# Keys through DRAM, chunked first weights, fewer sign instructions and a written-out order in a causal attention kernel

**Profiler page.** One profiled execution on the slowest core, in us unless ns is written; L12 is line 12 of the kernel. 1 busy time (PEld: TensorE's weight loads), 2 busy tenths in 40 slices (PEclk: granted clock), 3 DMA queues, 4 the chain that ended last, 5 costly groups with the idle time before them and its releaser, 6 DMA issues.

```text
span 361.0 us, 6441 instructions
## 1 busy us (share of the span) xinstructions
PE 336.4 (93%) x2048; PEld 153.7 (43%) x2048; DVE 265.1 (73%) x756; ACT 202.2 (56%) x282; POOL 77.6 (21%) x127
## 2 busy tenths in 40 slices
PE   1999998996999999999999999999999999999973
PEld 0555756553344453444434343333334333434331
DVE  1799989788447988989897998888988968310016
ACT  3563524028456566356466475666657577989710
POOL 3014432022223123212202002203030040321411
PEclk9999996996589999999999999999999999999998
DMA  7703055002203222202200200402104010000003
GB/s 258 251 29 116 3 92 83 6 12 110 45 2 56 44 50 47 49 2 47 45 1 5 44 5 0 87 22 65 42 31 77 2 62 2 5 1 2 0 2 116
DMA packets 11919, 17.32 MB, mean 48 GB/s; under 512 B 2352, under 2 KB 4144, under 8 KB 11888
## 3 DMA queue, kind: packets, MB, share of 16 engines
q1 hardware_dynamic: 10544, 16.26, 19.1%
q10 hardware_dynamic: 1344, 0.66, 0.6%
HBM read 8.26 MB, written 2.36 MB: 29 GB/s over the span
## 4 chain that ended last, share of the span: by engine, by line
PE 79%; DVE 8%; issue 5%; DMA 3%; ACT 2%; SPq 1%; POOL 1%; POOLq 0%; DVEq 0%; ACTq 0%
PE bank L951 19%; PE bank L935 16%; PE bank L916 12%; PE bank L968 9%; PE bank L884 9%; PE bank L995 6%; DMA w_qkv<-L_attn_Wv 2%; PE bank L959 2%; DVE bank L784 2%; PE bank L905 2%; DVE m_neg L779 1%; PE bank L983 1%; DVE shift L718 1%; DMA qst<-q_high 1%; SPq L532 1%
## 5 line engine op out<-in xcount | busy, mean ns | idle before, releaser
L678 ACT ACTIVATE probs<-bank 128x1024 f32<-128x1024 f32 (+2 forms) x160 | 147.1, 940 | 78.9 <-PE bank L935 78.5
L784 DVE CUSTOM_DVE_ANT_0 bank<-bank,causal 128x128 f32<-128x128 f32 (+3 forms) x256 | 118.5, 521 | 31.2 <-PE bank L916 30.7
L779 DVE TENSOR_REDUCE m_neg<-bank 128x2 f32<-128x1024 f32 x64 | 77.2, 1222 | 10.7 <-PE bank L916 10.3
L951 PE MATMUL bank<-probs,v_all 128*32 128x512 f32 (+3 forms) x768 | 81.5, 509 | 0.1
L935 PE MATMUL bank<-qst,kst 50*128 50x512 f32 (+3 forms) x384 | 73.5, 420 | 2.9 <-DVE m_neg L779 1.4
L607 POOL TENSOR_SCALAR_AFFINE_SELECT probs<-probs 128x512 f32<-128x512 f32 x64 | 40.6, 637 | 134.1 <-ACT probs L678 133.7
L935 PEld LDWEIGHTS bank<-qst,kst 50*128 50x128 f32 x384 | 34.4, 190 | 80.5 <-issue 79.7
L916 PE MATMUL bank<-kst,qst 48*128 48x512 f32 (+3 forms) x384 | 65.3, 385 | 2.9 <-ACT kst L669 1.2
L884 PE MATMUL bank<-w_qkv,xnT 128*128 128x256 f32 (+1 forms) x128 | 49.1, 518 | 1.8 <-DMA w_qkv<-L_attn_Wv 1.8
L916 PEld LDWEIGHTS bank<-kst,qst 48*128 48x128 f32 x384 | 35.7, 192 | 29.4 <-issue 25.9
L968 PE MATMUL bank<-w_linT,xnT 128*128 128x512 f32 x64 | 36.5, 661 | 0.0
(11 more groups left out here) (63 smaller groups left out, 217.4 us busy)
## 6 DMA issues: line engine op xcount, KB each, us to landing
x_ring<-L_attn_x SPq DMA_DIRECT2D x16, 256.0 KB, 3.1
qst<-q_high SPq DMA_DIRECT2D x64, 64.0 KB, 2.3
qst<-q_low SPq DMA_DIRECT2D x32, 64.0 KB, 2.3
out<-x_ring SPq DMA_DIRECT2D x8, 256.0 KB, 2.1
w_qkv<-L_attn_Wq SPq DMA_DIRECT2D x1, 1024.0 KB, 7.2
probs<-L_ffn_weight SPq DMA_DIRECT2D x1, 1024.0 KB, 10.5
w_qkv<-L_attn_Wo SPq DMA_DIRECT2D x1, 1024.0 KB, 5.1
qst<-m_home SPq DMA_DIRECT2D x32, 8.0 KB
```

The costliest lines, as they stand in the source:

```text
L678: act.activation(to, pair_view(b, p, w), ACT.Exp, scale=SM_SCALE).then_inc(exp_done, 1)
L779: dve.tensor_reduce(to, pair_view(b, p, w), AX.X, ALU.max, negate=True).then_inc(max_taken, 1)
L784: last = dve.tensor_tensor_reduce(scores, scores, causal[:, W - w:W], -1.0, -LOWEST, ALU.add, ALU.min, accum_out=to[:, i, r:r + 1])
L951: last = pe.matmul(bank[j * 2 * HD:(j + 1) * 2 * HD, ACC_BANK, W - w:W], v_all[:, g, kt, :], probs[:, r % PROBS, j, W - w:W], start=(kt == ...
```

**Timings so far.**

- time, median of 3 runs (range): 364.98 us (363.89 to 365.09)
- the profiled execution's time, and its span: 363.1 us, 361.0 us
- busy: TensorE (PE), VectorE (DVE), ScalarE (ACT), GpSimd (POOL): 336.4, 265.1, 202.2, 77.6 us
- shares of the chain that ended last: PE, DVE, issue, DMA: 79%, 8%, 5%, 3%

**Task.**

```python
def ternary_quantize_groupwise(w):                   # groups of 128 along the input
    g = w.reshape(out_f, num_groups, 128)
    scale = jnp.maximum(jnp.mean(jnp.abs(g), axis=-1, keepdims=True), 1e-8)
    w_norm = g / scale
    q = jnp.where(w_norm > 0.5, 1.0, jnp.where(w_norm < -0.5, -1.0, 0.0))
    return (q * scale).reshape(out_f, in_f)

xn = _layernorm(x)                                   # x: 1 x 1024 x 512
q, k, v = xn @ Wq, xn @ Wk, xn @ Wv                  # 32 heads of q, 8 of k and v, 16 wide
q, k = _apply_rope(q, cos, sin), _apply_rope(k, cos, sin)
scores = causal(einsum('bhqd,bhkd->bhqk', q, repeat(k, 4)) / 4)
s = softmax(scores) @ repeat(v, 4) @ Wo
g = _silu(xn @ ternary_quantize_groupwise(weight).T)
return x + s * g
```

**Modification.** The keys are turned like the queries, by one transpose of 128x128 for each tile into the bank for small work; ScalarE writes the high part, VectorE the low part. For each half of the keys two DMAs store the parts to DRAM, and, when these have landed, six DMAs load them into the stacked places of `kst`; the two rows of ones in each half of the partitions come through DRAM too. The weights of q, k and v are loaded in four chunks of 128 rows each, with a semaphore for each chunk, and the projection goes chunk by chunk. The signs of the gate's weight are taken in two VectorE instructions for each of four chunks; GpSimd subtracts them and multiplies by the scale. The row maxima are turned with the 32 columns as the transposed operand and a plain identity. The scheduler and its costs are taken out; the order of each engine's steps, and the banks, are written as strings of letters and digits.

```diff
-def all_steps():
...
-def plan():
...
-ORDERS, HOMES, PLANNED = plan()
+LETTERS = {
+    "PE": {"x": "x_turn", "p": "project", "q": "q_turn", "k": "k_turn", "w": "w_turn", "M": "max",
+           "S": "score", "V": "value", "r": "rows", "b": "back", "l": "linear", "m": "merge", "o": "out"},
...
+ORDER = {
+    "PE": "xpppppppxppppxpppqppppxxppxppxppkppxqppppkppqpppkppwppxppqpppkpppqppppqpppppkMMMpqMpMMpkpppkMMMMrqk"
...
+    "SP": "fffflklllsslsklslslsxxwlssllslslxxssllssoooxxolssxxoooo",
+}
+UNIT = ("0210212012121210120120120211021021020101201201120210201202101202120102020210210121012012012012010120"
...
+def in_order():
+    orders = {}
+    for engine, kinds in sequences().items():
+        ahead = {kind: iter(x) for kind, x in kinds.items()}
+        orders[engine] = [(kind, *next(ahead[kind])) for kind in map(LETTERS[engine].get, ORDER[engine])]
...
-            sp.dma_start(w_qkv[:, :, 0:D], wq.rearrange("(c p) n -> p c n", p=P)).then_inc(wqkv_in, 16)
+            for c in range(DC):
+                sp.dma_start(w_qkv[:, c, 0:D], wq[c * P:(c + 1) * P, :]).then_inc(wqkv_in[c], 16)
...
+            sp.wait_ge(made, 2)
+            sp.dma_start(ones_home, drained[:, 0:P]).then_inc(ones_stored, 16)
+            sp.wait_ge(ones_stored, 16)
+            for r in range(2):
+                to = kst[r * ROW + KD:r * ROW + KS, :, :].bitcast(F32).rearrange("p g t -> p (g t)")
+                sp.dma_start(to, ones_home.rearrange("(i a) n -> i (a n)", i=2)).then_inc(ones_in, 16)
+            def k_load(i):
+                sp.wait_ge(k_low_done, SPAN * (i + 1))
+                for part, tile in enumerate((k_high, k_low)):
+                    sp.dma_start(k_home[i, part], tile[:, :].bitcast(F32)).then_inc(k_stored, 16)
+                sp.wait_ge(k_stored, 32 * (i + 1))
+                for r in range(2):
+                    for slot, part in enumerate((0, 0, 1)):
+                        to = kst[r * ROW + slot * HD:r * ROW + (slot + 1) * HD, :, i * W:(i + 1) * W].bitcast(F32)
+                        sp.dma_start(to, k_home[i, part].rearrange("(g d) t -> d g t", d=HD)).then_inc(k_in[i], 16)
...
             def quantise(c):
-                pool.wait_ge(signs_done, NQ * (c + 1))
-                pool.tensor_tensor(w_lin[:, c, :], w_pos, w_neg, ALU.subtract).then_inc(quant_done, 1)
+                pool.wait_ge(signs_done, c + 1)
+                pool.tensor_tensor(w_pos[:, c, :], w_pos[:, c, :], w_neg[:, c, :], ALU.subtract).then_inc(sign_done, 1)
+                pool.wait_ge(sign_done, c + 1)
+                pool.tensor_tensor(by_block(w_lin, c), by_block(w_pos, c), over_blocks(q_scale, c), ALU.mult).then_inc(quant_done, 1)
...
-            for w, lo, hi in ((wk, D, QK), (wv, QK, QKV)):
-                act.dma_start(w_qkv[:, :, lo:hi], w.rearrange("(c p) n -> p c n", p=P)).then_inc(wqkv_in, 16)
+            for c in range(DC):
+                for w, lo, hi in ((wk, D, QK), (wv, QK, QKV)):
+                    act.dma_start(w_qkv[:, c, lo:hi], w[c * P:(c + 1) * P, :]).then_inc(wqkv_in[c], 16)
...
-            def k_split(t):
...
             def k_out(t):
                 act.wait_ge(k_turned, t + 1)
-                at = unit_banks("k_turn", t) * W
-                src = banks_flat[:, at:at + NG * P]
-                act.activation(kst[:, :, t * P:(t + 1) * P], by_chunk(src), ACT.Copy).then_inc(k_placed, 1)
+                if t >= SPAN:
+                    act.wait_ge(k_stored, 32)
+                act.activation(k_high[:, t % SPAN * P:(t % SPAN + 1) * P], bank[:, MISC_BANK, 0:P],
+                               ACT.Copy).then_inc(k_high_done, 1)
...
-            def signs(c, i):
+            def signs(c):
...
+                dve.tensor_tensor(by_block(w_pos, c), by_block(w_lin, c), over_blocks(q_above, c), ALU.is_gt)
+                dve.tensor_tensor(by_block(w_neg, c), by_block(w_lin, c), over_blocks(q_below, c),
+                                  ALU.is_lt).then_inc(signs_done, 1)
...
             def k_rest(t):
...
+                dve.tensor_tensor(k_low[:, tile], bank[:, MISC_BANK, 0:P], k_high[:, tile],
+                                  ALU.subtract).then_inc(k_low_done, 1)
...
             def project(t, i):
...
-                c, b = i % DC, unit_banks("project", t, 0)
-                lo, hi, dst = ((0, D, b), (D, QKV, b + 1))[i // DC]
+                c, b = i // 2, unit_banks("project", t, 0)
+                if t == 0 and i % 2 == 0:
+                    pe.wait_ge(wqkv_in[c], 48)
+                lo, hi, dst = ((0, D, b), (D, QKV, b + 1))[i % 2]
...
             def k_turn(t):
...
-                for g in range(NG):
-                    at = unit_banks("k_turn", t) * W + g * P
-                    both = k_parts[:, g, :, :].rearrange("p r n -> p (r n)")
-                    last = pe.matmul(banks_flat[:, at:at + P], both, ident_r[:, :], start=True, stop=True)
-                last.then_inc(k_turned, 1)
+                pe.wait_ge(roped_done, t + 1)
+                misc_free("k_turn", t)
+                pe.transpose(bank[:, MISC_BANK, 0:P], roped[:, t % 2, D:QK], ident[:, :]).then_inc(k_turned, 1)
...
             def score_for_max(n, s, p, h):
...
-                pe.wait_ge(k_placed, SPAN * (h + 1))
+                pe.wait_ge(k_in[h], 96)
...
-                pe.matmul(bank[0:SPAN * HG * 2, MISC_BANK, 0:P], parts, ident_r[:, :], start=True,
-                          stop=True).then_inc(row_turned, 1)
+                pe.transpose(bank[0:SPAN * HG * 2, MISC_BANK, 0:P], parts.bitcast(F32), ident[:, :]).then_inc(row_turned, 1)
```

More of the change, by code:

```diff
@@ L100, in blocks_needed @@
     return max(need) + 1
[L107 to L139, removed]
-def all_steps():
[L144 to L218, removed]
-    add("SP", "w_fetch", (), 0.5, [("PE", "project", NT - 1, 2 * DC - 1)])
-    for k, (t, lo, hi) in enumerate(PARTS):
-        if k < SPAN:
-            add("SP", "x_again", (t,), 0.5, [("ACT", "normalise", NT - 1)])
-        elif k < TAIL:
-            add("SP", "x_again", (t,), 0.5, [("SP", "write", FULL_TILES[t % SPAN])])
-        if k < SPAN or k >= TAIL:
-            add("SP", "write", (t,), 0.5, [("POOL" if k < TAIL else "DVE", "add", k)])
-        misc = "misc" if k < TAIL else None
-        copied = [("ACT", "merge", k - 2)] if k >= TAIL + 2 else []
-        add("PE", "merge", (k,), 0.107 * (hi - lo), [("DVE", "back", blocks_needed(k) - 1)] + copied, misc, [("ACT", "merge", k)])
-        used = [("PE", "out", k - 2, PARTS[k - 2][2] - 1)] if k >= 2 else []
-        add("ACT", "merge", (k,), 0.6, [("PE", "merge", k)] + used)
-        for c in range(lo, hi):
-            add("PE", "out", (k, c), 0.854, [("ACT", "merge", k), ("SP", "w_fetch")], misc if c == lo else None, [("DVE", "finish", k)])
-        adder = "POOL" if k < TAIL else "DVE"
-        old = [("POOL" if k - 2 < TAIL else "DVE", "add", k - 2)] if k >= 2 else []
-        add("DVE", "finish", (k,), 0.7, [("PE", "out", k, hi - 1)] + old)
-        again = [("SP", "x_again", t)] + [("POOL", "add", TAIL - 1)] * (k >= TAIL)
-        add(adder, "add", (k,), 1.3 if k < TAIL else 0.7, [("DVE", "finish", k)] + again)
-    return steps
@@ L242, in plan @@
-def plan():
-    steps = all_steps()
-    ahead = {e: {kind: list(reversed(x)) for kind, x in kinds.items()} for e, kinds in steps.items()}
-    reading = {kind: {x[0]: x[1] for x in steps[e][kind]} for kind, e in FED.items()}
-    orders = {e: [] for e in steps}
-    until = {e: 0.0 for e in steps}
-    known, homes, held = dict(ARRIVALS), {}, []
-    free = {"unit": list(range(UNITS)), "misc": [0]}
-    fed = {kind: [] for kind in FED}
-    tiles, last, now, times = "full", None, 0.0, set(ARRIVALS.values())
-    def come(facts):
-        return all(known.get(f, 1e9) <= now for f in facts)
-    def turn(kind, args, takes):
-        key = TURNS_FOR["PE"][kind] + CHANGE * (TILES.get(kind, "full") != tiles)
-        if kind in FED:
-            fed[kind] = [x for x in fed[kind] if x[1] not in known]
-            left = max(0.0, until[FED[kind]] - now) + sum(x[0] for x in fed[kind])
-            key += SLOPE[kind] * left - HURRY[kind] * (left < SHORT[kind])
-        elif kind in ("linear", "out", "project") and not takes:
-            key -= GO_ON
-        elif kind == "value":
-            more = ahead["PE"]["value"][-2:-1]
-            key -= AFTER_ROUND * (last == "value") + MORE_ROUNDS * any(come(x[2]) for x in more)
-        if kind in FIRST and args[0] < SPAN:
-            key += AT_FIRST + FIRST.index(kind)
-        return key
-    while any(x for kinds in ahead.values() for x in kinds.values()):
-        for h in [h for h in held if come(h[2])]:
-            free[h[0]].append(h[1])
-            held.remove(h)
-        started = False
-        for e in steps:
-            if until[e] > now + 1e-9:
-                continue
-            best = None
-            for kind, rank in TURNS_FOR[e].items():
-                if not ahead[e][kind]:
-                    continue
```

(193 more changed lines are left out.)

32 lines of the change are left out of this document (8 added, 24 removed).

**Forecast.** The prediction took TensorE to bound the kernel from the first projection to near the end. Its terms, -5.8 - 1 - 1 + 3 = -4.8 us, gave 360 us, range 354.5 to 364.8.

**Outcome.** The changed kernel takes 388.53 us (median of 4 runs, 382.25 to 390.07) against 364.44 us before, where 360 us was predicted. The profiled execution of the change is its fastest run, 382.25 us, with a span of 380.5 us and a mean granted clock of 0.931; its other runs show 0.916 to 0.925. Its span is 19.5 us longer than that of the kernel before (361.0 us).

What follows compares the result with a forecast made beforehand.

Steps and rivals of the forecast that it cites:

- seven eighths of the key turns: Projection stage: one transpose of about 0.11 us replaces 0.84 us of matmuls per key tile; eight tiles save 5.8 us.
- an earlier start: First projection: it waits 1.8 us for its weights; loading by chunks lets it begin earlier, counted as 1 us.
- the relief of VectorE and the new order: Projection stage: fewer sign instructions on VectorE and the new order give fewer small stalls, counted as 1 us.
- the price of the key loads: Before the first maximum: six loads of 256 KB take about 7 us, from 5.1 us for a 1 MB load.
- the round trip: Keys through DRAM: about 9 us from last low part to first maximum, 5 to 6 us covered, 3 us stall.
- the second half of the keys has time enough: Second half of the keys through DRAM: it has time enough; no stall was counted for it.
- its other side: Round trip takes some 15 us beside query loads; TensorE stands 10 before the first maximum, again behind; about 368 us, slower 0.10.

**Why the prediction was wrong.**

The change moves the stacking of the keys from TensorE to DMA through DRAM, and these key loads are the main cause of the loss. With all of them moved to an idle stretch, and the rest of the change left in, the kernel took 356.8 us (averages here and below); with them where the change has them it took 385.7: the key loads cost 28.8 us, and all the rest of the change gains 8.0 us against the 364.8 us of the kernel before, measured beside it. The prediction put the cost at 3 us and the gain at 7.8 us.

**The gain: near in the sum, by its parts only in one.** The prediction took 5.8 us for seven eighths of the key turns, 1 us for an earlier start and 1 us for the relief of VectorE and the new order. The trace shows the turn of a tile holding the chain for 0.11 us in place of 0.84, as reckoned. The earlier start did not come: the first transpose ran at 8.95 us, against 6.78 before, and the first projection at 10.73, against 9.69. Ten DMA issues on ScalarE, against four, push its first table load from 3.08 to 6.08 us; with the weights loaded whole again, and the keys early, the first transpose ran at 6.5 us in place of 9.9. That kernel took 357.4 us against 356.8, a difference that the spread of the runs does not tell from none; there the early key fill held up the query loads, so it doesn't price the chunks in the change. Between the traces of the kernel before and of the one with all keys early, TensorE is busy 10.8 us less (336.4 and 325.6 us; the key turns' own matmuls went from 10.1 to 2.4) and idle 5.4 us more. So more was taken off TensorE than the prediction counted, and the later start and other waits took part of it back: that the sum came out so near is in part luck. How the 8.0 us divide among the parts of the change is not shown.

**The first error: the price of the key loads.** The prediction took 7 us for six loads of 256 KB, from a load of 1 MB into 128 partitions that landed in 5.1 us. This term was mis-sized: it measured 15.2 us. A key load writes 16 partitions. From the first issue to the first maximum these 15.2 us passed, with the DMA engines full (share 1.08) at 120 GB/s. The same bytes loaded four ways in an idle stretch showed why the price could not be carried over: 768 KB took 4.4 us into 128 partitions, and 8.1 us into 16 at a time; from just-written DRAM or from an input made no difference. The Trainium skill, page "SBUF — State Buffer", section "Door 1: The DMA port swizzle", gives 104 GB/s for partitions 0 to 15 and 328 for all 128, because a DMA's rate depends on how many of SBUF's ports its partitions reach; the 115 to 120 and 345 GB/s here are in the same ratio, about a third. By that table of the Trainium skill, which has 189 GB/s for partitions 0 to 31 and 196 for 0 to 63, a load to 48 partitions can do better than one to 16; here it was better by little (7.5 against 8.1 us, 153 against 120 GB/s). Whether it is the ports, no run here tests by itself: the narrow loads also read their rows in another order than the wide one.

**The second error: what stands in front in the queue.** The prediction began the round trip with the last low part, at 51.0 us in the trace. SyncE was then still issuing six query loads at 0.6 us each, and the first store went out at 53.6 us. With this the path from the last low part to the first maximum is 21 us, where 9 were counted: 2.6 us until the first store goes out, 3.3 for the stores, 15.2 for the loads. TensorE had 7.7 us of work for it, and stood for 13.3 us, where the prediction had 3. With only this first half of the keys put back behind the turns, the kernel took 371.8 us: the first hole costs 15.0 us.

**The third error: "the second half of the keys has time enough".** It has, but the query loads behind it in the same queue have not. At 118.6 us six key loads were issued ahead of the next block's queries; a query load that else lands in 2.4 us took 9.5, and TensorE stood for 8.7 us. With the second half of the keys filled early, and the query loads in the same order, this hole was gone. It accounts for the other 13.9 us.

**Where those 13.9 us are.** The wait was 8.7 us. The granted clock of TensorE fell to half (1.2 GHz) during both holes and stayed low behind them. From 120 to 150 us it was 0.77 in the profiled execution of the change, and 1.00 with the second half early. The kernel before and the one with the keys early have a low stretch in this part too (0.80 from 90 to 120 us, and 0.50 from 72 to 90), so a low clock does not need a hole of this size; but the same 1992 matmuls kept TensorE busy for 329.7 us in the change, 327.3 us with the second half early and 325.6 us with all keys early. Between the two traced executions, 382.25 and 371.33 us, that accounts for the second hole: of 10.9 us TensorE stood still for 8.5 more and was 2.4 longer at the same matmuls. The other 3 us lie mostly between the traced execution of the change and the average of its runs, 385.7 us. The other two of that average had a lower granted clock (0.917 and 0.925 against 0.931) and left no trace, so why they took longer stays open.

**What the prediction had as its other side** was this very mechanism, a round trip of 15 us with 10 us of standing still and more behind it, at 368 us with a chance of 0.10. The kind was right; it lacked the narrow target and the issues in front, which make the 15 us 21, and a hole of 8.7 us at the second half of the keys, 60 us later.

**What to carry to other kernels.**

Price a DMA by a row that writes the same number of partitions, not by bytes: here 16 partitions at a time went at a third of the rate of 128, with the DMA engines shown as about full in both (shares of 1.05 and 0.92). When work is moved from a full engine to a queue, count the path from the last producer to the first consumer, with the issues ahead of it in that queue, and count what the burst does to the transfers behind it, even where the burst itself has time. In a kernel with fixed orders a late load stops everything that comes after it in the list, so the work placed in front of its consumer must cover the whole path: here 7.7 us were placed before a path of 21.

**What the runs showed of the hardware that was not expected.**

A load of 768 KB into 48 partitions took 7.5 us, and three loads of 256 KB into 16 partitions each took 8.1 us: to write three times as many partitions at once bought almost nothing, while 128 partitions took 4.4 us. The port map of the Trainium skill, page "SBUF — State Buffer", section "Door 1: The DMA port swizzle", would let 48 consecutive partitions use eight ports of sixteen, four of them for two thirds of the bytes. That fits a rate between those of 16 and 128 partitions, nearer to the lower one (120, 153 and 345 GB/s); no run here tested it by itself.
